# Splitting expert weights piece by piece in the first stage of a MetaFormer block

## The edit

`w1` and `w3` are cut in twelve pieces of 512 columns. In pairs 1 to 6 of the first stage, each piece is loaded to one of two raw buffers, ScalarE copies its high part and VectorE subtracts its low part, and both parts are stored in DRAM (`w_dram`). Near the end of the second stage four loads bring the parts back to where the experts read them. The routing weights come in slices of 256 KB between the pieces. The load of `w2` stands behind the first eight tile loads.

```diff
+PIECE = 512
+PIECES = E * HID // PIECE
+        w_dram = nc.dram_tensor("w_dram", (2, 2, P, E * HID), F32).ap()
-        w1_raw, w3_raw = star_area[:, 0:E * HID], star_area[:, HALF_STAR:HALF_STAR + E * HID]
+        w_raw = [turned_b[:, k * PIECE:(k + 1) * PIECE] for k in range(2)]
+        spare = area(shared[:, :], 5 * NF * MED)
+        w_high = [spare(PIECE), spare(PIECE)]
+        w_low = [spare(PIECE), star[:, 0, PAIRS - 1, :]]
...
 # SyncE, first stage
+            def load_piece(n):
+                w, cols = n // PIECES, slice(n % PIECES * PIECE, (n % PIECES + 1) * PIECE)
+                sp.dma_start(w_raw[n % 2], io[("w1", "w3")[w]][:, cols]).then_inc(S[f"raw_in{n % 2}"], 16)
+
+            def store_piece(n):
+
+                w, cols = n // PIECES, slice(n % PIECES * PIECE, (n % PIECES + 1) * PIECE)
+                sp.wait_ge(S["split_hi"], n + 1)
+                sp.dma_start(w_dram[w, 0, :, cols], w_high[n % 2]).then_inc(S[f"high_out{n % 2}"], 16)
+                sp.wait_ge(S["split_lo"], n + 1)
+                sp.dma_start(w_dram[w, 1, :, cols], w_low[n % 2]).then_inc(S[f"low_out{n % 2}"], 16)
+            for n in range(2):
+                load_piece(n)
...
-            sp.dma_start(sp2[0:HALF, 0:5], io["sp2_even"]).then_inc(S["route_in"], 16)
-            sp.dma_start(sp2[HALF:P, 0:4], io["sp2_odd"]).then_inc(S["route_in"], 16)
-            for g in range(2):
-                sp.dma_start(rw2[HALF * g:HALF * g + HALF], io["rw2"]).then_inc(S["route_in"], 16)
+            def load_routing(n):
+
+                half = slice(HALF * (n % 2), HALF * (n % 2) + HALF)
+                if n < TAPS:
+                    sp.dma_start(sp2[half, n // 2], io[("sp2_even", "sp2_odd")[n % 2]][:, n // 2]).then_inc(S["route_in"], 16)
+                else:
+                    sp.dma_start(rw2[half], io["rw2"]).then_inc(S["route_in"], 16)
+            for n in range(2):
+                load_routing(n)
+            for n in range(2 * PIECES):
+                store_piece(n)
+                if n + 2 < 2 * PIECES:
+                    load_piece(n + 2)
+                if n + 2 < TAPS + 2:
+                    load_routing(n + 2)
             sp.dma_start(xs_dram[E * REGION:ROWS, :], io["pads"][E * P:2 * E * P, :]).then_inc(S["pad_far"], 16)
...
 # SyncE, second stage
                     sp.wait_ge(S["b_u"], 12)
-                    sp.dma_start(w1_raw, io["w1"]).then_inc(S["w1_in"], 16)
-                    sp.dma_start(w3_raw, io["w3"]).then_inc(S["w3_in"], 16)
+                    for b in range(2):
+                        sp.wait_ge(S[f"high_out{b}"], 16 * PIECES)
+                        sp.wait_ge(S[f"low_out{b}"], 16 * PIECES)
+                    for w, at in ((0, 0), (1, HALF_STAR)):
+                        sp.dma_start(w_lo[:, at:at + E * HID].bitcast(F32), w_dram[w, 1]).then_inc(S["w_lo_in"], 16)
+            sp.wait_ge(S["b_w"], 6 * PAIRS)
+            sp.dma_start(w1_hl[0].bitcast(F32), w_dram[0, 0]).then_inc(S["w_hi_in"], 16)
...
+            sp.wait_ge(S["b_y"], 2 * PAIRS)
+            sp.dma_start(w3_hl[0].bitcast(F32), w_dram[1, 0]).then_inc(S["w_hi_in"], 16)
+            first_of_round(0)
+            sp.wait_ge(S["b_vt"], 2 * PAIRS - 2)
+            for j in range(BUFS):
+                load(j)
             sp.wait_ge(S["b_cross"], 2 * PAIRS)
             sp.dma_start(w2s, io["w2"]).then_inc(S["w2_in"], 16)
-            first_of_round(0)
-            sp.wait_ge(S["b_vt"], 2 * PAIRS)
-            for j in range(BUFS):
-                load(j)
...
 # ScalarE
+            def split_high(i):
+
+                for k in range(2):
+                    act.wait_ge(S[f"raw_in{k}"], i * 16)
+                    wait_done(act, S[f"high_out{k}"], i * 16 - 16)
+                    act.activation(w_high[k].bitcast(F32R), w_raw[k], ACT.Copy).then_inc(S["split_hi"], 1)
+
             def phase_a(i, u):
                 if not deferred(i):
                     star_relu(i)
...
                     star_square(PAIRS - 2)
+                if not first(i) and not last(i, PAIRS):
+                    split_high(i)
                 act.wait_ge(S["a_conv"], i + 1)
...
-            def weight_high(n):
-
-                act.wait_ge(S[("w1_in", "w3_in")[n]], 16)
-                if n == 0:
-                    act.wait_ge(S["b_w"], 6 * PAIRS)
-                else:
-                    act.wait_ge(S["b_y"], 2 * PAIRS)
-                act.activation((w1_hl, w3_hl)[n][0], (w1_raw, w3_raw)[n], ACT.Copy).then_inc(S["w_hi"], 1)
...
 # TensorE, ahead of the experts
-            pe.wait_ge(S["w_hi"], 2)
-            pe.wait_ge(S["w_lo"], 2)
+            pe.wait_ge(S["w_hi_in"], 32)
+            pe.wait_ge(S["w_lo_in"], 32)
...
 # VectorE
+            def split_low(i):
+
+                for k in range(2):
+                    dve.wait_ge(S["split_hi"], i * 2 + k - 1)
+                    wait_done(dve, S[f"low_out{k}"], i * 16 - 16)
+                    dve.tensor_tensor(w_low[k].bitcast(F32R), w_raw[k], w_high[k], ALU.subtract).then_inc(S["split_lo"], 1)
+
...
                     normalise("a", i + 2, u)
+                if not first(i) and not last(i, PAIRS):
+                    split_low(i)
...
-            def weight_low(n):
-
-                dve.wait_ge(S["w_hi"], n + 1)
-                for c in range(0, E * HID, 512):
-                    cols = slice(c, c + 512)
-                    op = dve.tensor_tensor((w1_hl, w3_hl)[n][1][:, cols], (w1_raw, w3_raw)[n][:, cols],
-                                           (w1_hl, w3_hl)[n][0][:, cols].bitcast(F32), ALU.subtract)
-                op.then_inc(S["w_lo"], 1)
```

More of the change, by code:

```diff
@@ L295, in metaformer @@
         sw_c, prod, cross = ([vb(512), vb(512)] for _ in range(3))
-        u_c, y_c = ([[vb(512), vb(512)] for _ in range(2)] for _ in range(2))
+        u_c, y_c = zip(*[([vb(512), vb(512)], [vb(512), vb(512)]) for _ in range(2)])
         star_area = star[:].rearrange("p a b n -> p (a b n)")
@@ L356, in metaformer @@
         S = {n: ctx.enter_context(nc.semaphore(n)) for n in (
-            "ident_in consts_in tab_in x_in0 x_in1 x_in2 x_in3 route_in w1_in w3_in w2_in w_hi w_lo pad_zero coef_zero mhalf_set coef_ps "
+            "ident_in consts_in tab_in x_in0 x_in1 x_in2 x_in3 route_in raw_in0 raw_in1 split_hi split_lo high_out0 high_out1 low_out0 low_out1 w2_in w_hi_in w_lo_in pad_zero coef_zero mhalf_set coef_ps "
             "coef_hi coef_lo coef_in a_stats a_aggr a_eps a_rstd a_norm a_tr a_xl wp_in wp_hi wp_lo a_xc a_xp a_pw a_conv a_rw1 a_relu_s "
@@ L805, in phase_b @@
                     spatial(i + 1)
-                if i == PAIRS - 1:
-                    weight_high(1)
                 if i >= 2:
@@ L810, in phase_b @@
                 branch_copy(i, u, 0)
-                if i == PAIRS - 2:
-                    weight_high(0)
                 branch_copy(i, u, 1)
@@ L943, in _ @@
             mm.then_inc(S["coef_ps"], 1)
-            pe.wait_ge(S["route_in"], 64)
+            pe.wait_ge(S["route_in"], 16 * (TAPS + 2))
             pe.wait_ge(S["w_zero"], 2)
@@ L1293, in _ @@
             spectrum_copy(PAIRS - 2)
+            dve.wait_ge(S["low_out1"], 16 * PIECES)
             star_scale(PAIRS - 1)
@@ L1505, in phase_b @@
                     filter_products(i + 1, 1 - u, 1)
-                if i == PAIRS - 1:
-                    weight_low(0)
                 if i >= 2:
                     logit_copy(i - 2, u)
-                if i == PAIRS - 1:
-                    weight_low(1)
                 if i in (3, 5):
```

## The program it belongs to

```python
x = x + _L0_conv_ref(_ln_c(x), ...)
t = _to_tokens(x)
t = t + _L0_ffn_ref(_ln_t(t), gate_w, w1, w3, w2)
...
# _L0_conv_ref: routing weights from two small conv nets, then
xp = star_scale * jnp.square(jax.nn.relu(xp)) + star_bias
xf = jnp.fft.rfft2(xp, axes=(1, 2), norm='ortho')
xs = jnp.fft.irfft2(xf * weight, s=(H, W), axes=(1, 2), norm='ortho')
out = xp * spatial_weight + xs
...
# _L0_ffn_ref: top 2 of 8 experts for each of 4096 tokens, width 128, hidden 384
for e in range(E):
    h = jax.nn.silu(xf @ w1[e].T) * (xf @ w3[e].T)
    y = h @ w2[e].T
    out = out + combine[:, e:e + 1] * y
```

## The kernel as it stood

| | |
|---|---|
| time, median of 3 runs (lowest to highest) | 377.04 us (375.46 to 380.55) |
| the profiled execution: time, span | 376.44 us, 374.7 us |
| busy share of the span: PE, DVE, ACT, POOL | 86%, 63%, 46%, 59% |
| 30 to 40 us, first stage: busy PE, DVE, ACT, POOL | 9.98, 7.28, 4.96, 6.80 us |
| 30 to 40 us, first stage: data moved by DMA | 6 GB/s |
| 150 to 156 us, load of `w1` and `w3`: data moved by DMA | 399 GB/s |
| mean granted clock of PE | 0.957 |

### Its profile

The page is one execution under the profiler, slowest core; times in us unless marked ns, Lnnn a source line. Parts: engine busy times, 40 slices in busy tenths (PEclk is TensorE's granted clock), DMA queues, the critical chain, the costliest instruction groups (busy, mean ns, idle before and its releaser), DMA issues.

```text
span 374.7 us, 7340 instructions
## 1 busy us (share of the span) xinstructions
PE 320.7 (86%) x2167; PEld 269.8 (72%) x2167; DVE 236.7 (63%) x729; ACT 170.9 (46%) x347; POOL 222.5 (59%) x257
## 2 busy tenths in 40 slices
PE   1799999997089999889849999999999999998930
PEld 0566666633048887767728989999999999998920
DVE  2476666445364549999977678778545455445844
ACT  2355555432122544326606644447455454556833
POOL 3377444130276866688787577167777777773550
PEclk9999999999679999999958999999999999999985
DMA  7992000001732223924231313232433323228535
GB/s 194 319 203 84 3 0 0 0 3 31 161 93 59 56 58 76 346 64 160 88 86 55 91 57 94 53 80 79 122 100 94 86 81 86 77 79 283 196 108 196
DMA packets 26075, 38.40 MB, mean 102 GB/s; under 512 B 5508, under 2 KB 16280, under 8 KB 25512
## 3 DMA queue, kind: packets, MB, share of 16 engines
q1 hardware_dynamic: 20408, 28.64, 27.9%
q0 software_dynamic: 4320, 8.92, 7.1%
q10 hardware_dynamic: 1312, 0.40, 0.7%
HBM read 22.16 MB, written 12.60 MB: 93 GB/s over the span
## 4 chain that ended last, share of the span: by engine, by line
PE 64%; DVE 11%; POOL 9%; DMA 8%; issue 5%; SPq 2%; ACT 1%; POOLq 0%; DVEq 0%; ACTq 0%
PE psum L1130 17%; PE psum L1114 10%; PE psum L916 9%; PE psum L1107 5%; POOL xs_dram L653 4%; PE psum L905 3%; PE psum L1010 3%; PE psum L896 3%; PE psum L983 3%; POOL shared L638 2%; DMA T<-in_x 2%; PE psum L1022 2%; PE psum L1099 2%; POOL y_dram L683 2%; PE psum L928 1%
## 5 line engine op out<-in xcount | busy, mean ns | idle before, releaser
L683 POOL DMA_INDIRECT y_dram<-spec,idx_scatter x71 | 68.9, 970 | 28.9 <-issue 18.3
L653 POOL DMA_INDIRECT xs_dram<-images,idx_dispatch x64 | 63.2, 988 | 31.9 <-issue 18.2
L1130 PE MATMUL psum<-RS,xgt_hl 128*128 x142 | 51.9, 365 | 4.1 <-DVE shared L1547 3.6
L832 ACT ACTIVATE shared<-psum 128x384 f32<-128x384 f32 x71 | 34.4, 489 | 40.3 <-PE psum L1130 40.1
L1547 DVE TENSOR_TENSOR shared<-shared,psum 128x384 f32<-128x384 f32 x71 | 38.0, 553 | 19.9 <-ACT shared L832 19.5
L1130 PE MATMUL psum<-w_hi,xgt_hl 128*128 x142 | 48.6, 342 | 0.0
L1130 PE MATMUL psum<-w_lo,xgt_hl 128*128 x142 | 37.5, 345 | 0.0
L580 POOL TENSOR_TENSOR buf<-star 128x512 f32<-128x512 f32 (+1 forms) x8 | 10.2, 1269 | 41.7 <-DVE star L1193 41.7
L1553 DVE COPY spec<-psum 128x256 f32<-128x256 f32 (+1 forms) x36 | 15.1, 420 | 31.0 <-PE psum L1099 26.9
L983 PE MATMUL psum<-RS,coef 128*128 128x512 f32 x48 | 20.8, 510 | 15.0 <-DMA RS<-r_dram 11.8
L916 PE MATMUL psum<-xp_s,sp 128*64 128x256 f32 x288 | 33.1, 383 | 0.0
(11 more groups left out here) (203 smaller groups left out, 678.4 us busy)
## 6 DMA issues: line engine op xcount, KB each, us to landing
shared<-xs_dram SPq DMA_DIRECT2D x71, 65.0 KB, 2.1
star<-in_w SPq DMA_DIRECT2D x2, 1536.0 KB, 8.8
rw<-spec SPq DMA_DIRECT2D x8, 256.0 KB, 3.5
turned_b<-spec SPq DMA_DIRECT2D x8, 256.0 KB, 4.1
images<-y_dram SPq DMA_DIRECT2D x8, 256.0 KB, 4.7
out<-T SPq DMA_DIRECT2D x8, 256.0 KB, 2.0
spec<-in_w SPq DMA_DIRECT2D x1, 1536.0 KB, 7.4
shared<-in_sp_even SPq DMA_DIRECT2D x1, 1280.0 KB, 14.3
```

The source lines that it names most:

```text
L653: pool.indirect_dma_start(xs_dram, bass.IndirectOffsetOnAxis(ap=idx_dispatch[:, b, k, t:t + 1], axis=0), XR[:, 2 * b + t // 4, t % 4, :], ...
L683: pool.indirect_dma_start(y_dram, bass.IndirectOffsetOnAxis(ap=idx_scatter[:, j:j + 1], axis=0), yo[:, b * P:b * P + P], None).then_inc(S[ ...
L832: act.activation(silu[j % 2], p_h1[j % 2][:, 0:HID], ACT.Silu).then_inc(S["f_silu"], 1)
L1130: mm = pe.matmul(h[:, 0:HID], xgt[j // 2 % 2][xs][:, j % 2 * P:j % 2 * P + P], w_hl[ws][:, cols], start=(n == 0), stop=(n == 2))
```

## Measured

Change in run time: +9.5%.

With the change the kernel took 413.89 us (median of 4 runs, 412.75 to 416.67) against 378.38 us before on the same chip: a ratio of 1.095, 95% interval 1.087 to 1.103, slower by 35.5 us. The profiled execution has a span of 414.9 us (374.7 before); it is the slowest of the four (416.67 us), so distances read from the two traces (40.2 us by the spans) come out above the 35.5 us of the medians.

The account below looks back on a forecast made before the run. The prediction took TensorE to set the first stage's pace, with ScalarE's split delaying the ReLU it needs. It summed 377 + 16 - 2 (overlap) - 0.5 (hand-over) to about 391 us, range 383 to 399.

Parts of the forecast that it names:

- the order of ScalarE's work: First stage: ScalarE splits a pair's pieces after the squares, ending near 52.3, and before the ReLU at 54.8 us.
- the size of the delay of the ReLU in each pair: First stage: ReLU 2.5 to 3.5 us late; pairs 2 to 5 pay about 3 us each, pair 6 about 4; +16 us.
- TensorE sets the pace of the first stage, and the busy time of the splits fits in: First stage: a pair runs from 47.2 to 56.2 us; splits add about 1.2 us on ScalarE, 1.4 on VectorE, within slack.
- The split waits for the refill, and the ReLU stands behind it: First stage: raw buffers refill only after VectorE's previous low split; second piece lands near 57, its split ends near 57.7 us.
- Two microseconds back because transfers may overlap: First stage: perhaps 2 us less than the +16 us if transfers overlap well.
- Half a microsecond back at the hand-over: Hand-over to experts: VectorE loses 7.4 us of low splits, but TensorE waited for the first expert tile; 0.5 us back.
- The other side: First stage: raw pieces land within 2.5 us before the ReLU, period stays 9 us; hand-over gives 2 to 4; 373 us.

## Afterwards

### Why the prediction was right in direction and wrong in size

Measured were 413.9 us, 35.5 us more than before. The forecast was slower, 391 us in a range of 383 to 399. The direction was right for the reason that the forecast gave, the order of ScalarE's work. The step that failed is the size of the delay of the ReLU in each pair: about 3 us in the forecast, 6.5 to 8.1 us in the run.

The main cause of the outcome: the change puts ScalarE's split of a weight piece ahead of the ReLU that TensorE needs in each pair, and both raw buffers and the second high buffer are released by transfers that SyncE issues only after VectorE's low split of the pair before. That low split itself follows TensorE's transforms, which wait for the ReLU. This closes a circle of about 16 us (15.5 to 16.8) over a stage whose work takes 9 us a pair. Two runs show it. With the high split moved behind the ReLUs and nothing else changed the kernel took 378.0 us. With four raw and four high buffers in place of two and two, and the split left where the change has it, it took 376.6 us, as before. Both keep all the new work and traffic.

Point by point:

- **TensorE sets the pace of the first stage, and the busy time of the splits fits in.** Right. With four raw and four high buffers the pair takes 9.0 us with PE busy for 8.97, VectorE for 6.58 and ScalarE for 5.64 us.
- **The split waits for the refill, and the ReLU stands behind it.** Right. ScalarE waits 38.5 us in all for raw pieces in the first stage, and PE waits 28.0 us for the ReLU.
- **The size: the second raw piece lands near 57, the ReLU is 2.5 to 3.5 us late, 3 us for each of four pairs and 4 for pair 6, 16 us in all.** This is the term that was mis-sized. The ReLU starts 14.9 us after the forward transforms of the pair before began (60.48 less 45.54) where it was 7.6 (54.80 less 47.22): 7.4 us late. The ReLUs of pairs 2 to 6 add 6.5, 7.8, 7.3, 6.8 and 8.1 us to the kernel before, 36.5 us of the 39.6 by which the first stage is longer; most of the rest lies behind the last wait, where TensorE works at a granted clock of 0.71 (10.7 us to the end of the stage, 7.9 before).

  Two things make up the difference. First, the transfers: from the end of the first low split to the landing of the second refill it took 8.3 us (51.6 to 59.9), not the 5 that the forecast had. SyncE needed 2.5 us just to issue the six transfers up to that refill (51.63 to 54.09), and the refill then took 5.8 us, where transfers of its size in the second stage take a median of 3.5. The forecast divided 1.6 MB by 399 GB/s, with neither issue time nor the 3.5 us; that rate was read from loads of 1.5 MB alone, while here the engines moved 2.1 MB at 248 GB/s (a routing slice and a store issued behind the refill ran beside it). Second, the clock: after 5.1 us of idle PE the granted clock was 0.50, the 1.2 GHz level, and the forward transforms took 3.6 us for 1.9. The normalisation, the low split and so the next refill follow them: the low split ended 6.1 us after the transforms began, not 4.8, so the slower clock lengthens the circle itself. Kept busy with idle products during the wait, TensorE held its clock, the period fell from 16.0 to 14.3 us and the time to 408.2 us. The Trainium skill, on the page "TensorE: Matmul & The Clock Gate" (section "What's actually happening"), says that the default state is the throttled one and that activity releases it. By that rule a wait that leaves TensorE idle costs more than its own length, and the trace agrees (0.50 behind the wait, 1.00 in the kernel that has no wait).
- **Two microseconds back because transfers may overlap.** Wrong: they got in each other's way. With the routing weights loaded whole at the start, so that no slice stood ahead of the second refill or behind it, that refill took 3.7 us in place of 5.8 and the kernel 401.7 us.
- **Half a microsecond back at the hand-over.** Right in kind. The changed kernel shows no gain there (115.5 us from the end of the first stage to the first expert product, 114.8 before). With the first-stage splitting left out and only the hand-over as changed, the kernel took 375.9 us, a ratio of 0.996 (0.993 to 0.999), so it is worth some 1.5 us (0.3 to 2.8). The 7.4 us of low splits that left VectorE had stood beside a wait for the dispatch and the first tiles, which still ends last (the last dispatch landed at 187.9 before).
- **The other side: pieces land in time, period of 9 us, 373 us.** The pieces did not land in time in the change as written. With four raw and four high buffers the 9 us period came back, and even then the time was 376.6 us, not 373.

One reading failed on the way and is worth telling: with four raw buffers and two high ones the kernel was expected at 377 to 384 us and took 399.7. ScalarE had stopped waiting for refills, but now waited up to 4.9 us a pair for the store of its second high part, issued by SyncE behind the same low split.

What stays open: how the 36 us split exactly between waiting and clock. Keeping TensorE busy took off 5.7 us by medians and 9.2 us by profiled spans, and the intervals of the two ratios overlap. Also open is why the burst was slower than the load of `w1` and `w3`: the mix with stores, the smaller transfers and the issue time were not taken apart.

### What to carry to other kernels

Work that fits an engine's idle time by its length can still cost time by its place: in a program that runs in order, ask what the new instruction waits for and which critical instruction stands behind it, and follow every buffer that it uses back to its release, through the program order of the queue that issues the transfers as well. Here moving the split behind the critical instruction, or giving all its buffers a whole pair of slack, each removed the loss; giving that slack to the raw buffers alone did not (399.7 us). The Trainium skill has the short form on the page "DMA: Bandwidth & Descriptors" (section "Rules for kernel authors"): issue the DMA early, do compute, wait on its semaphore late; the runs agree, 413.9 us with the wait early in the pair and 378.0 us with it late.

When a wait inside a feedback is costed, take issue time and the landing of the last transfer of the burst from a row in which the same mix of loads and stores runs, and add what the lowered clock does to the work that closes the circle.

### What the runs showed of the hardware

A burst of 256 KB loads and stores in one queue went slower than loads of 1.5 MB: the second refill, sixth of its burst, landed 8.3 us after the first issue. In that stretch the transfer engines moved 2.1 MB (248 GB/s, 79% busy), where 399 GB/s had been read while `w1` and `w3` were loaded. A 256 KB load took a median of 3.5 us from issue to landing in the second stage of the kernel before, and 5.8 us as the sixth of this burst. As a steady stream with nobody waiting on it, the same mix ran at 231 GB/s beside a PE that was never idle and lost nothing by it; the transfer engines were 73% busy, so that rate is not shown to be a limit.

A wait of 5 us cost about 1.7 us more by the clock, anew in each of the pairs (16.0 us a pair with TensorE idle in the wait, 14.3 with idle products in it): the granted clock stood at 0.50 behind the wait, had come back to 1.00 later in the same pair (52 to 56 us) and fell again with the next wait, 0.80 over the whole pair.
